# Two score steps side by side on one query tile, a bias in three bf16 parts, an identity made on the chip, and new instruction orders

## The chip, the cores and the metric

The kernel runs on the 8 cores of one Trainium2 chip. Each core takes two of the 16 batch elements (called b=0 and b=1 below) and works alone; nothing is exchanged. The time of a run is the device time of the slowest core in microseconds (us). Shorter is better.

## The reference, cut to what matters

For each batch element (128 tokens, 128 features) four stages follow each other, and every one needs all of the one before it:

```
x = rotate(x, theta, phi)                                  # pairs of features turned by an angle
x = layernorm(x + up(expert(gelu(x @ down_W.T + down_b)))) * gamma + beta
q, k, v = (x2 @ Wq + bq), (x2 @ Wk + bk), (x2 @ Wv + bv)   # x2: layernorm(x), scaled by the timestep
p = softmax(q_h k_h^T / sqrt(8) + bias_h, masked)          # 16 heads of 8 features, bias 128x128 a head
x = x2 + (p v) @ Wo + bo;  x = x + W2 @ gated(W1 @ ln(x) + b1) + b2
h = norm over the tokens(...) * gamma_s + beta_s           # style from a small table
y = x + sum over the top 2 of 8 experts of gate * (relu(h @ w1_e + b1_e) @ w2_e + b2_e)
```

The kernel computes all 8 experts for every token and weighs them with gates, of which six are zero. The products of the experts and of p with v are made of bf16 parts: a float32 operand is split into a high and a low bf16 part, and three products (high x high, low x high, high x low) are added in PSUM.

## The kernel before, in words

Everything is written out by hand: each engine has one list of steps, in the order in which it runs them, and semaphores between them. A step waits only for its own data, but whatever is listed behind a waiting step on the same engine waits too. So the order of the lists is the schedule. The lists stand at the ends of `block.tensor` (TensorE, PE in rows), `block.vector` (VectorE, DVE), `block.scalar` (ScalarE, ACT) and `block.gpsimd` (GpSimd, POOL). `block.sync` issues the loads.

**Zero products.** `filler(bank, n)` (line 752) issues n products of a tile of zeros into a bank that nobody reads. They stand in TensorE's list where it would otherwise wait. They come in three widths: 11 of 512 columns at the very start, 82 of 256 and 68 of 128.

**Front (0 to 17 us).** `vec` holds angles and indices, DVE reduces the angles to sines' range (lines 1179 to 1217), ACT takes the sines, DVE builds the turned down-weights (`down_cosine`, `down_rotated`) and the rotation matrices (`rotation_cosine`, `rotation_whole`, from an identity and a pair-swapped identity that the load `turn` brings), POOL multiplies the adapter's experts with one-hots (`picked`, line 386). TensorE then runs `adapter_down`, `adapter_residual`, `adapter_up`; layernorms follow, and x2T, the input of attention, is made by `modulated`.

**Attention (17 to 42 us).** Eight steps s: four heads each (32 feature rows of q and k), s = 0 to 3 for b=0 and 4 to 7 for b=1. Before, `scores(s)` (line 889) multiplies all 128 rows of `q_g[b, g]`, in which only the 32 rows of group g are not zero, with `k_bd`, 512 columns, float32, which is two records of the trace. `q_g` is filled by four `queries` on ACT for b=0, and by `query` on ACT and `padded` on POOL for b=1. Each step then goes on: `maxima` (DVE, subtracts from the bias and finds row minima, line 1347), `exps` (ACT, line 583), `transposes` (PE), `turned_high` (ACT), `turned_low` (DVE), `context` (PE). Between the steps stand the splits of the expert weights (`weights_high` on ACT, `weights2_high` on DVE, `weights_low` and `weights2_low` on POOL), and b=0's further way: `attention_out`, `turn_ff`, `ff_up`, `ff_down`, `turn_style`. `ff_bias` (line 940) adds the bias of the gated layer as a product of 4 rows, float32.

**Tail of b=0 (42 to 48 us).** `turn_style(0)`, `style_centred(0)`, `mixture_in(0)`, `mixture_low(0)` give hT, with which `router(0)` and the experts begin.

**Experts (48 to 75 us).** 16 units (8 experts for each b), each `expert_up` and `expert_down` of 12 bf16 products of 128 columns, with `hidden`, `hidden_high`, `hidden_low` and `gated_sum` on ACT, DVE and POOL between.

Of the kernel before, what the change touches and what calls it, by code (L numbers as in the profile page):

```python
# [13 lines left out]
ALU = mybir.AluOpType  # L14
# [12 lines left out]
HG = 4  # L27
# [9 lines left out]
E = 8  # L37
# [15 lines left out]
def table(*columns):  # L53
# [10 lines left out]
    ("idx", 3 * NB), ("angle", 2 * NB), ("offset", 3 * NB), ("freq", 1), ("turned_sign", 1), ("iota_p", 1), ("e16", 4), ("down_b", 1),  # L64
    ("b_scale", 1), ("b_shift", 1), ("bq", 1), ("bk", 1), ("bv", 1), ("bo", 1), ("b2", 1), ("g2", 1), ("beta2", 1), ("ln_g", 1), ("ln_b", 1),
    ("group4", GROUPS), ("hyp_b1", 1), ("hyp_b2", 1), ("sty_b1", 1), ("sty_g", 1), ("sty_b", 1), ("head4", HG))

MAT, NMAT = table(
    ("adapt_w", 128), ("rep_a", A), ("down_w", A), ("down_swap", A), ("ident", 128), ("swap", 128),
# [11 lines left out]
PIECES = (("vec", "VEC", None, None, 128), ("early", "MAT", "adapt_w", "ident", 128), ("turn", "MAT", "ident", "gamma_rows", 128), ("sml", "SML", None, None, A + 1),  # L81
# [21 lines left out]
def build(nc, xT, bias, mask, flat, experts, out):  # L103
    with ExitStack() as ctx:
# [31 lines left out]
        ident = mat("ident")  # L136
        ident_bf = sb("ident_bf", [128, 128], BF16)
        maskneg = sb("maskneg", [128, T], BF16)
        idle = sb("idle", [128, 512], BF16)
# [5 lines left out]
        red = [sb(f"red{n}", [128, 3 * NB]) for n in range(8)]  # L145
        trig = sb("trig", [128, 3 * NB])
# [28 lines left out]
        q_g, q_sb = sb("q_g", [128, NB, GROUPS, S]), sb("q_sb", [128, S])  # L175
# [44 lines left out]
        ADDED = ()  # L220

# [59 lines left out]
        p_idle, p_ones, p_bf, p_mask, p_hid1, p_eps = [sem(n) for n in ("p_idle", "p_ones", "p_bf", "p_mask", "p_hid1", "p_eps")]  # L281
        p_dve, p_pool = sem("p_dve"), sem("p_pool")
        p_red, p_sin, p_cos, p_step, p_emb_e, p_emb_d, p_emb = [sem(n) for n in ("p_red", "p_sin", "p_cos", "p_step", "p_emb_e", "p_emb_d", "p_emb")]
        p_zero = sem("p_zero")
        p_picked, p_hots, p_passed, p_wsel, p_bsel, p_wsel_sb = [sem(n) for n in ("p_picked", "p_hots", "p_passed", "p_wsel", "p_bsel", "p_wsel_sb")]
        p_wcomb, p_wcomb_sb, p_wsel0 = sem("p_wcomb"), sem("p_wcomb_sb"), sem("p_wsel0")
# [10 lines left out]
        s_qT, s_kbd, s_vst, s_v_low = sem("s_qT"), sem("s_kbd"), sem("s_vst"), sem("s_v_low")  # L297
# [41 lines left out]
        def _(sp):  # L339
            load(sp, "vec")  # L340
            sp.dma_start(x_sb[:, :, :].rearrange("p b s -> p (b s)"), xT).then_inc(s_x, 16)
            load(sp, "turn")
# [23 lines left out]
        def _(pool):  # L366
# [7 lines left out]

            step(pool.memset(neghalf[:, :], -0.5))
            pool.memset(eps_one[:, :], LN_EPS).then_inc(p_eps, 1)
# [5 lines left out]
            for b in range(NB):  # L382
                ins = pool.tensor_scalar(onehot4v[:, :, b], vec("e16"), idp[:, b:b + 1], None, ALU.is_equal)
            step(ins)
            pool.wait_ge(s_piece["early"], 16)
            pool.tensor_tensor(picked[:, :, :, :],
                               mat("adapt_w").rearrange("p (j a) -> p j a", j=4).unsqueeze(2).to_broadcast([128, 4, NB, A]),
                               onehot4v[:, :, :].unsqueeze(3).to_broadcast([128, 4, NB, A]), ALU.mult).then_inc(p_picked, 1)
            pool.wait_ge(s_piece["turn"], 16)
            pool.tensor_copy(ident_bf[:, :], ident).then_inc(p_bf, 1)  # L390
# [3 lines left out]
            pool.tensor_scalar(ln_g2[:, :], vec("ln_g"), vec("ln_g"), None, ALU.mult).then_inc(p_vectors, 1)  # L394

# [32 lines left out]
            def padded(b):  # L428
                pool.wait_ge(s_query, 1)
                pool.tensor_tensor(q_g[:, b, :, :], q_sb[:, :].unsqueeze(1).to_broadcast([128, GROUPS, S]),  # L430
                                   vec("group4").unsqueeze(2).to_broadcast([128, GROUPS, S]), ALU.mult).then_inc(s_qT, GROUPS)

# [1323 lines left out]
```

## Time and profile before

| what | value |
|---|---|
| three runs | 79.80, 80.14, 80.47 us; median 80.14 us |
| the profiled execution's own time | 79.8 us |
| its span, first to last instruction of the slowest core | 77.2 us |
| so outside of the span | 2.6 us |
| TensorE busy | 72.0 us (93%) |
| VectorE, ScalarE, GpSimd busy | 58.8, 53.4, 41.7 us |

The spans of the eight cores go from 76.4 to 77.2 us. In the rows below a line gives the start in us from the beginning of the span, the time it covers, the engine, the line of the kernel, the operation, out<-in by the names of the program, partitions and elements, and a count; in square brackets stands the idle time of the engine ahead of it and what ended it. TensorE's products are pipelined: of two that follow each other the distance between their starts is what one costs, and the time given for one (its pipeline included) is longer.

### The profile page before, as it was taken

How to read it: one execution, taken by the hardware profiler on the slowest of the kernel's cores; microseconds unless marked ns; L12 is line 12 of the kernel's file. 1: busy time of each engine (PE TensorE's matmuls, PEld its weight loads, DVE VectorE, ACT ScalarE, POOL GpSimd, SP SyncE). 2: the span in 40 equal slices, each digit the busy share in tenths (PEclk: the TensorE clock that was granted, in tenths of full speed). 3: DMA queues.
4: the chain of work that ended last, by engine and by line, in shares of the span. 5: the costliest groups of instructions: out<-in, count | busy, mean ns of one | idle time of the engine just before them, and what ended most of it. 6: DMA issues, size and time to landing. Idle time of an engine off the chain costs nothing.

```text
span 77.1 us, 2330 instructions; the slowest of 8 cores (76.4 to 77.2 us)
## 1 busy us (share of the span) xinstructions
PE 72.0 (93%) x825; PEld 57.8 (75%) x825; DVE 58.8 (76%) x236; ACT 53.4 (69%) x146; POOL 41.7 (54%) x61
## 2 busy tenths in 40 slices
PE   3999999969999999999999999999999999979960
PEld 1327778754379985368979987998999999869940
DVE  3898559866969568877996588569699888799940
ACT  0627564499999897978995323799879889855300
POOL 3338047006600789992599789991992608441400
PEclk9999999999999999999999999999999999999999
DMA  0839999989999996100000000000000000010001
GB/s 14 178 109 256 269 283 323 247 276 318 324 338 368 361 304 221 38 4 0 0 9 0 0 0 0 0 9 0 0 4 9 0 0 0 0 43 0 0 0 38
DMA packets 3751, 8.37 MB, mean 109 GB/s; under 512 B 691, under 2 KB 2068, under 8 KB 3740
## 3 DMA queue, kind: packets, MB, share of 16 engines
q1 hardware_dynamic: 3552, 8.08, 34.2%
q10 hardware_dynamic: 188, 0.14, 0.8%
q8 instruction: 6, 0.10, 0.5%
q14 instruction: 5, 0.04, 0.2%
HBM read 8.09 MB, written 0.13 MB: 107 GB/s over the span
## 4 chain that ended last, share of the span: by engine, by line
PE 93%; DVE 2%; issue 1%
PE bank L752 24%; PE bank L889 9%; PE bank L1004 5%; PE bank L900 5%; PE bank L988 5%; PE bank L1006 5%; PE bank L990 5%; PE bank L989 5%; PE bank L1005 5%; PE bank L940 3%; PE bank L947 3%; PE bank L876 2%; PE bank L954 2%; PE bank L972 1%; PE bank L914 1%; PE bank L915 1%
## 5 line engine op out<-in xcount | busy, mean ns | idle before, releaser
L752 PE MATMUL bank<-idle 128*128 128x256 bf16 (+2 forms) x161 | 21.3, 274 | 1.2 <-DVE idle L1164 1.2
L752 PEld LDWEIGHTS bank<-idle 128*128 128x128 bf16 x161 | 13.2, 101 | 5.0 <-issue 2.8
L426 POOL TENSOR_TENSOR w_low<-w_sb,w_high 128x512 bf16<-128x512 f32 x8 | 9.6, 1205 | 7.9 <-DVE w_high L1465 7.9
L439 POOL TENSOR_TENSOR hide_low<-hide,hide_high 128x512 bf16<-128x512 f32 x8 | 9.2, 1158 | 8.2 <-ACT hide_high L647 8.1
L1004 PE MATMUL bank<-w_high,hide_high 128*128 128x128 bf16 x64 | 11.2, 219 | 0.6 <-DVE acc L1497 0.6
L1006 PE MATMUL bank<-w_high,hide_low 128*128 128x128 bf16 x64 | 11.2, 219 | 0.0
L1005 PE MATMUL bank<-w_low,hide_high 128*128 128x128 bf16 x64 | 11.2, 219 | 0.0
L988 PE MATMUL bank<-hT_high,w_high 128*128 128x128 bf16 x64 | 11.1, 219 | 0.0
L990 PE MATMUL bank<-hT_high,w_low 128*128 128x128 bf16 x64 | 11.1, 219 | 0.0
L989 PE MATMUL bank<-hT_low,w_high 128*128 128x128 bf16 x64 | 11.1, 219 | 0.0
L640 ACT ACTIVATE hide<-bank,mat_sb 128x128 f32<-128x128 f32 x32 | 9.1, 366 | 2.6 <-PE bank L990 1.5
L647 ACT ACTIVATE hide_high<-hide 128x512 bf16<-128x512 f32 x16 | 9.3, 630 | 1.4 <-DVE hide L1478 1.3
L583 ACT ACTIVATE probs<-negs,negmax 128x128 f32<-128x128 f32 x32 | 9.9, 390 | 0.0
L422 POOL TENSOR_TENSOR w_low<-w_sb,w_high 128x512 bf16<-128x512 f32 x8 | 9.3, 1187 | 0.3 <-ACT w_high L555 0.3
L889 PE MATMUL bank<-k_bd,q_g 128*128 128x512 f32 x16 | 8.2, 602 | 0.6 <-DVE k_bd L1330 0.6
L1347 DVE CUSTOM_DVE_ANT_0 negs<-bank,bias_sb 128x128 f32<-128x128 f32 x32 | 7.3, 287 | 1.2 <-PE bank L889 0.9
L1486 DVE SCALAR_TENSOR_TENSOR hide_low<-hide,hide_high 128x512 bf16<-128x512 f32 x8 | 7.2, 913 | 0.8 <-ACT hide_high L647 0.8
L1362 DVE TENSOR_TENSOR pT_low<-bank,pT_high 128x512 bf16<-128x512 f32 x8 | 5.4, 686 | 2.2 <-ACT pT_high L589 2.0
L1004 PEld LDWEIGHTS bank<-w_high,hide_high 128*128 128x128 bf16 x64 | 6.2, 98 | 1.1 <-issue 0.7
L988 PEld LDWEIGHTS bank<-hT_high,w_high 128*128 128x128 bf16 x64 | 6.3, 99 | 0.5 <-issue 0.3
L1497 DVE SCALAR_TENSOR_TENSOR acc<-bank,gates,acc 128x128 f32<-128x128 f32 x16 | 5.5, 346 | 1.4 <-PE bank L1006 1.3
L989 PEld LDWEIGHTS bank<-hT_low,w_high 128*128 128x128 bf16 x64 | 6.3, 98 | 0.0
(208 smaller groups left out, 177.0 us busy)
## 6 DMA issues: line engine op xcount, KB each, us to landing
w_sb<-in_experts SPq DMA_DIRECT2D x8, 512.0 KB, 15.4
bias_sb<-in_bias SPq DMA_DIRECT2D x4, 512.0 KB, 9.6
mat_sb<-in_flat SPq DMA_DIRECT2D x1, 516.0 KB, 13.8
mat_sb<-in_flat SPq DMA_DIRECT2D x3, 128.0 KB, 4.7
mat_sb<-in_flat SPq DMA_DIRECT2D x1, 192.0 KB, 5.4
mat_sb<-in_flat SPq DMA_DIRECT2D x1, 144.0 KB, 4.9
x_sb<-in_xT SPq DMA_DIRECT2D x1, 128.0 KB, 2.5
out<-acc SPq DMA_DIRECT2D x2, 64.0 KB, 2.2
```

The costliest lines, as they stand in the source:

```text
L422: pool.tensor_tensor(w1_low[:, e, :], w_sb[:, e, 0:FF], w1_high[:, e, :], ALU.subtract).then_inc(s_w_low, 1)
L426: pool.tensor_tensor(w2_low[:, e, :], w_sb[:, e, FF:], w2_high[:, e, :], ALU.subtract).then_inc(s_w2_low, 1)
L583: ins = act.activation(probs[:, b, h, :], negs[:, g, j, :], ACT.Exp, scale=-1.0, bias=negmax[:, b, h:h + 1])
L647: act.activation(hide_high[:, slot, :], hide[:, slot, :], ACT.Copy if on_act(n) else ACT.Relu).then_inc(s_high, 1)
L752: pe.matmul(bank, idle[:, 0:128], idle[:, 0:bank.shape[1]], start=True, stop=True)
L889: pe.matmul(score_bank(s)[:, :], q_g[:, b, g, :], k_bd[:, b, :, :].rearrange("p j k -> p (j k)"), start=False, stop=True).then_inc(s_score, 1)
L988: pe.matmul(bank[:, col], w1_high[:, e, col], hT_high[:, b, :], start=True, stop=False)
L989: pe.matmul(bank[:, col], w1_high[:, e, col], hT_low[:, b, :], start=False, stop=False)
L990: ins = pe.matmul(bank[:, col], w1_low[:, e, col], hT_high[:, b, :], start=False, stop=True)
L1004: pe.matmul(down_bank(n), hide_high[:, slot, tok], w2_high[:, e, col], start=(c == 0), stop=False)
L1005: pe.matmul(down_bank(n), hide_high[:, slot, tok], w2_low[:, e, col], start=False, stop=False)
L1006: ins = pe.matmul(down_bank(n), hide_low[:, slot, tok], w2_high[:, e, col], start=False, stop=(c == FC - 1))
```

## The change

1. **Score products.** `q_g`, `queries` and `padded` go. `query(b)` writes q once to `q_sb[:, b]`. `scores(first)` issues two products, one for each of two steps, on 32 rows of q and k each: steps 0 and 1, 2 and 3, 4 and 5, 6 and 7.
2. **Bias of the gated layer.** POOL splits b1 into three bf16 parts (`bias_split`, six small steps); `ff_bias` issues three bf16 products of 4 rows instead of one float32 product.
3. **Identity.** POOL makes `ident` and `swap` with two `affine_select` from a cleared tile; the load `turn` (128 KB) goes.
4. **Front.** The angle reduction handles one set of angles instead of two; the cosine is taken as the sine of a quarter turn minus the absolute value. `picked` moves from POOL to DVE (`chosen_rows`). DVE's clearing of `q_g` goes, and the tile of zeros is 128 columns wide, repeated for wider products. `inverse_root(0, b)` moves from POOL to ACT, and `biased_out(0)` on ACT goes ahead of attention.
5. **Orders.** All four lists are in a new order, and the zero products are 12 of 512 columns, 43 of 256 and 70 of 128.

```diff
-            def scores(s):
-
-                b, g = divmod(s, GROUPS)
-                pe.wait_ge(s_qT, s + 1 if b == 0 else NB * GROUPS)
-                pe.wait_ge(s_kbd, b + 1)
-                pe.matmul(score_bank(s)[:, :], q_g[:, b, g, :], k_bd[:, b, :, :].rearrange("p j k -> p (j k)"), start=False, stop=True
-                          ).then_inc(s_score, 1)
+            def scores(first):
+
+                for s in SETS[first]:
+                    b, g = divmod(s, GROUPS)
+                    rows = slice(g * GR, (g + 1) * GR)
+                    pe.wait_ge(s_query, b + 1)
+                    pe.wait_ge(s_kbd, b + 1)
+                    pe.matmul(score_bank(s)[:, :], q_sb[rows, b, :], k_bd[rows, b, :, :].rearrange("p j k -> p (j k)"), start=False, stop=True
+                              ).then_inc(s_score, 1)
...
+        SETS = {0: (0, 1), 2: (2, 3), 4: (4, 5), 6: (6, 7)}
...
-                pe.matmul(bank[:, lo * S:hi * S], ffb("b1_rows", FC), ffb("half_chunk", FC, lo * S, (hi - lo) * S), start=True, stop=False)
+                pe.wait_ge(p_split, 2)
+                for k, part in enumerate((b1_high, b1_mid, b1_low)):
+                    pe.matmul(bank[:, lo * S:hi * S], part[:, :], chunk[:, lo * S:hi * S], start=(k == 0), stop=False)
...
+            step(pool.memset(clear[:, :], 0.0))
+            pool.affine_select(ident[:, :], clear[:, :], pattern=[[-1, 128]], compare_op=ALU.not_equal, fill=1.0, base=0,
+                               channel_multiplier=1).then_inc(p_ident, 1)
+            pool.affine_select(swap[:, :].rearrange("p (q r) -> p q r", r=2), clear[:, :].rearrange("p (q r) -> p q r", r=2),
+                               pattern=[[-2, 64], [1, 2]], compare_op=ALU.not_equal, fill=1.0, base=-1,
+                               channel_multiplier=1).then_inc(p_ident, 1)
...
+            def bias_split():
+                b1 = ffb("b1_rows", FC)
+                pool.wait_ge(s_piece["ffb"], 16)
+                pool.tensor_copy(chunk[:, :], ffb("half_chunk", FC)).then_inc(p_split, 1)
+                step(pool.tensor_copy(b1_high[:, :], b1))
+                step(pool.tensor_tensor(b1_rest[0][:, :], b1, b1_high[:, :], ALU.subtract))
+                step(pool.tensor_copy(b1_mid[:, :], b1_rest[0][:, :]))
+                step(pool.tensor_tensor(b1_rest[1][:, :], b1_rest[0][:, :], b1_mid[:, :], ALU.subtract))
+                pool.tensor_copy(b1_low[:, :], b1_rest[1][:, :]).then_inc(p_split, 1)
...
-            queries(0, 0)
-            queries(0, 1)
-            queries(0, 2)
-            queries(0, 3)
+            query(0)
```

Three places show what the new orders do. TensorE, where attention begins, before (L833, L838 and L844 project k, q and v, L825 turns x2's input, L889 are scores, L876 masks, L752 zero products):

```order
L752 MATMUL bank<-idle 128x256 x4
L833 MATMUL bank<-x2T,mat_sb 128x128
L825 MATMUL bank<-mat_sb,nrm 128x128
L838 MATMUL bank<-x2T,mat_sb 128x128
L889 MATMUL bank<-k_bd,q_g 128x512
L876 MATMUL bank<-maskneg,ident_bf 128x512
L844 MATMUL bank<-mat_sb,x2T 128x128
L889 MATMUL bank<-k_bd,q_g 128x512 x2
```

and of the change (L837, L842, L829, L848, L895, L880, L756 in the same roles):

```order
L753 MATMUL bank<-idle 128x256
L837 MATMUL bank<-x2T,mat_sb 128x128
L842 MATMUL bank<-x2T,mat_sb 128x128
L829 MATMUL bank<-ident,nrm 128x128
L848 MATMUL bank<-mat_sb,x2T 128x128
L895 MATMUL bank<-k_bd,q_sb 128x512 x2
L880 MATMUL bank<-maskneg,ident_bf 128x512
L837 MATMUL bank<-x2T,mat_sb 128x128
L756 MATMUL bank<-idle 128x128 x12
```

The scores now come in twos, v is projected ahead of them, and the second k follows at once. TensorE again, from b=0's `turn_style` (L959) to the first expert product (L988), before:

```order
L752 MATMUL bank<-idle 128x256 x4
L959 MATMUL bank<-mat_sb,nrm 128x128
L752 MATMUL bank<-idle 128x256 x4
L920 MATMUL bank<-mat_sb,ctxv 128x128
L854 MATMUL bank<-mat_sb,x2o 128x128
L752 MATMUL bank<-idle 128x256 x5
L925 MATMUL bank<-mat_sb,ctxT 128x128
L752 MATMUL bank<-idle 128x256 x24
L963 MATMUL bank<-mat_sb,hT 128x8
L929 MATMUL bank<-mat_sb,nrm 128x128
L752 MATMUL bank<-idle 128x256 x3
L940 MATMUL bank<-ffb_sb 128x256
```

and of the change (L966 is `turn_style`, L970 the router, L995 the first expert product):

```order
L966 MATMUL bank<-ident,nrm 128x128
L753 MATMUL bank<-idle 128x256 x6
L926 MATMUL bank<-ident,ctxv 128x128
L858 MATMUL bank<-ident,x2o 128x128
L753 MATMUL bank<-idle 128x256 x4
L931 MATMUL bank<-mat_sb,ctxT 128x128
L753 MATMUL bank<-idle 128x256 x6
L970 MATMUL bank<-mat_sb,hT 128x8
L753 MATMUL bank<-idle 128x256 x2
L995 MATMUL bank<-hT_high,w_high 128x128
```

Of 40 zero products of 256 columns on this way 18 are left, and `turn_ff(1)` and its bias have moved behind the first experts. VectorE, from `moments(3, 0)` (L1305) to `ff_normed(0)` (L1310), with `turned_low` (L1362) and `weights2_high` (L1465) between, before:

```order
L1305 BN_AGGR mv<-st 128x2
L1362 TENSOR_TENSOR pT_low<-bank,pT_high 128x512
L1465 CAST w_high<-w_sb 128x512
L1362 TENSOR_TENSOR pT_low<-bank,pT_high 128x512
L1465 CAST w_high<-w_sb 128x512
L1310 TENSOR_SCALAR nrm<-bank,mv,rstd 128x128
```

and of the change (L1374 is `turned_low`, L1322 `ff_normed(0)`):

```order
L1317 BN_AGGR mv<-st 128x2
L1374 TENSOR_TENSOR pT_low<-bank,pT_high 128x512
L1322 TENSOR_SCALAR nrm<-bank,mv,rstd 128x128
L1379 RECIPROCAL rsum<-bank 128x16
L1313 BN_STATS st<-bank 128x6
```

Between the two one `turned_low` is left of two, and no split of w2; three of the eight splits of w2 now stand behind `mixture_low(0)`.

## Rows read from the trace of the kernel before

**Rows 1.** Spans and granted TensorE clock of the cores
```profile
core 7: 77.2 us, clock 1.000
```

**Rows 2.** The page, busy time, share of span and instructions
```profile
PE 72.0 (93%) x825; PEld 57.8 (75%) x825; DVE 58.8 (76%) x236; ACT 53.4 (69%) x146; POOL 41.7 (54%) x61
```

**Rows 3.** The page: chain that ended last, share of the span by engine
```profile
PE 93%; DVE 2%; issue 1%
```

**Rows 4.** Timeline of TensorE: three stretches of zero products
```profile
1.18 4.87 PE L752 MATMUL bank<-idle 128*128 128x512 bf16 x11 [1.18 <-DVE idle L1164]
...
40.58 1.00 PE L752 MATMUL bank<-idle 128*128 128x128 bf16 x15
...
43.82 2.78 PE L752 MATMUL bank<-idle 128*128 128x256 bf16 x24
```

**Rows 5.** Timeline of TensorE: two score steps and what follows
```profile
18.57 1.88 PE L889 MATMUL bank<-k_bd,q_g 128*128 128x512 f32 x4
20.29 0.38 PE L876 MATMUL bank<-maskneg,ident_bf 128*128 128x512 bf16 x1
```

**Rows 6.** Timeline of TensorE, windows 9.5:9.65 and 9.93:10.05, adapter_up
```profile
9.51 0.38 PE L787 MATMUL bank<-wcomb,hid 33*128 33x128 f32 x2
...
9.72 0.28 PE L787 MATMUL bank<-wcomb,hid 33*128 33x128 f32 x2
9.93 0.27 PE L792 MATMUL bank<-onehot_s,sty_sb 32*64 32x2 f32 x2
```

**Rows 7.** Timeline of TensorE: ff_bias and the next transposes
```profile
32.69 0.69 PE L940 MATMUL bank<-ffb_sb 4*128 4x256 f32 x2
33.31 0.66 PE L900 MATMUL bank<-mat_sb,probs 128*128 128x128 f32 x4
```

**Rows 8.** Timelines of DVE, POOL and PE in the front
```profile
3.94 0.59 DVE L1196 TENSOR_TENSOR red<-red 128x4 f32<-128x4 f32 x1
10.03 0.30 DVE L1301 BATCH_NORM_STATS2 st<-bank 128x6 f32<-128x128 f32 x1 [1.18 <-PE bank L787]
...
3.90 0.61 POOL L386 TENSOR_TENSOR picked<-mat_sb,onehot4v 128x256 f32<-128x256 f32 x1
17.41 0.83 POOL L418 TENSOR_SCALAR x2p<-x2T,vec_sb 128x128 f32<-128x128 f32 x1 [3.63 <-DVE x2T L1285]
...
15.81 0.39 PE L833 MATMUL bank<-x2T,mat_sb 128*128 128x128 f32 x2
17.13 1.10 PE L889 MATMUL bank<-k_bd,q_g 128*128 128x512 f32 x2 [0.60 <-DVE k_bd L1330]
```

**Rows 9.** Timeline of ACT in attention; windows, all engines
```profile
16.57 1.51 ACT L562 ACTIVATE q_g<-bank,bq_scaled 32x128 f32<-32x128 f32 x4
...
19.69 3.03 ACT L583 ACTIVATE probs<-negs,negmax 128x128 f32<-128x128 f32 x10
...
17.00:28.40 11.40, 11.26 (x128) 8.39 (x129) 8.63 (x44) 10.90 (x30) 5.09 (x6) 1.00 1.00 331
28.40:42.00 13.60, 13.60 (x136) 9.90 (x135) 11.31 (x53) 11.96 (x33) 11.05 (x13) 1.00 0.13 48
```

**Rows 10.** Timelines of DVE and PE in the tail of b=0
```profile
40.87 0.41 DVE L1310 TENSOR_SCALAR nrm<-bank,mv,rstd 128x128 f32<-128x128 f32 x1
44.02 0.30 DVE L1301 BATCH_NORM_STATS2 st<-bank 128x6 f32<-128x128 f32 x1 [0.73 <-PE bank L925]
45.92 0.83 DVE L1411 TENSOR_TENSOR hT_low<-hT,hT_high 128x128 bf16<-128x128 f32 x1
...
42.15 0.27 PE L959 MATMUL bank<-mat_sb,nrm 128*128 128x128 f32 x1
46.44 0.29 PE L963 MATMUL bank<-mat_sb,hT 128*128 128x8 f32 x2
47.77 0.23 PE L988 MATMUL bank<-hT_high,w_high 128*128 128x128 bf16 x1
```

**Rows 11.** Windows: the experts' stretch (PE, PEld, DVE, ACT, POOL, clock)
```profile
55.00:68.90 13.90, 13.90 (x236) 13.36 (x233) 12.12 (x34) 11.72 (x36) 7.99 (x9) 1.00 0.03 8
```

More of the change, by code:

```diff
@@ L1077, in _ @@
+            transposes(5)
+            context(4)
+            filler(spare(1), 3)
             turn_ff(0)
-            transposes(5)
+            transposes(6)
             ff_bias(1)
@@ L1202, in _ @@
+            at_c3 = mark(dve.scalar_tensor_tensor(three[:, turns], whole[:, turns], -C3, two[:, turns], ALU.mult, ALU.add))
             dve.wait_ge(p_dve, at_big)
             at_n = mark(dve.tensor_scalar(whole[:, steps], big[:, steps], ROUND, None, ALU.subtract))
+            dve.wait_ge(p_dve, at_c3)
+            dve.tensor_scalar(red[7][:, turns], three[:, turns], PI_LO, -PI_LO, ALU.min, ALU.max).then_inc(p_red, 1)
+            dve.scalar_tensor_tensor(red[7][:, others], three[:, turns], -1.0, three[:, turns], ALU.mult, ALU.max).then_inc(p_red, 1)
@@ new lines, in _ @@
+            dve.wait_ge(p_dve, at_n)
+            at_c1 = mark(dve.scalar_tensor_tensor(one[:, steps], whole[:, steps], -C1, ang[:, :], ALU.mult, ALU.add))
+            at_c3 = mark(dve.scalar_tensor_tensor(three[:, steps], whole[:, steps], -C3, vec("offset"), ALU.mult, ALU.add))
+            dve.wait_ge(p_dve, at_c1)
+            at_c2 = mark(dve.scalar_tensor_tensor(two[:, steps], whole[:, steps], -C2, one[:, steps], ALU.mult, ALU.add))
+            at_c = mark(dve.tensor_scalar(idc[:, :], idf[:, 0:NB], 0.0, float(E1 - 1), ALU.max, ALU.min))
@@ L1204, in _ @@
+            dve.wait_ge(p_dve, at_c2)
+            at_sum = mark(dve.tensor_tensor(four[:, steps], two[:, steps], three[:, steps], ALU.add))
             dve.wait_ge(p_dve, at_c)
             at_far = mark(dve.tensor_tensor(beyond[:, :], idf[:, 0:NB], idc[:, :], ALU.subtract))
-            dve.wait_ge(p_dve, at_n)
-            at_c1 = mark(dve.scalar_tensor_tensor(one[:, steps], whole[:, steps], -C1, ang[:, :], ALU.mult, ALU.add))
-            at_c3 = mark(dve.scalar_tensor_tensor(three[:, steps], whole[:, steps], -C3, vec("offset", 2 * NB, NB), ALU.mult, ALU.add))
@@ L1209, in _ @@
-            dve.wait_ge(p_dve, at_c1)
-            at_c2 = mark(dve.scalar_tensor_tensor(two[:, steps], whole[:, steps], -C2, one[:, steps], ALU.mult, ALU.add))
-            dve.tensor_scalar(onehot_v[:, :], idf[0:E1, 0:NB], vec("iota_p", rows=E1), None, ALU.is_equal).then_inc(p_hots, 1)
-            dve.wait_ge(p_dve, at_c2)
-            at_sum = mark(dve.tensor_tensor(four[:, steps], two[:, steps], three[:, steps], ALU.add))
-            dve.tensor_scalar(onehot_e[:, :], idc[0:E1, :], vec("iota_p", rows=E1), None, ALU.is_equal).then_inc(p_hots, 1)
@@ L1595, in _ @@
             route(3, 0)
+            weights2_high(6)
             gate_weights(0)
-            hidden(1)
+            hidden(3)
             gate_sum(0)
```

471 lines of the change are left out of this document (229 added, 242 removed).

## The prediction

> **What bounds the kernel now.** I read the cores first: all eight end within 0.8 us, the slowest in 77.2 us at a granted clock of 1.000 [rows 1]. So no core is throttled, and the span of one stands for all. The page gives TensorE 72.0 us busy, 93% [rows 2], and 93% of the chain that ended last [rows 3]. Read quickly, this is a kernel bound by products. But part of them are zero products, which stand where TensorE would wait: 11 + 82 + 68 of them. From the starts of their neighbours [rows 4], one costs (46.44 - 43.82) / 24 = 0.109 us at 256 columns and (1.00 - 0.22) / 14 = 0.056 us at 128. That is 2.4 GHz. The first eleven cost 4.87 - 0.63 = 4.24 us over ten distances, 0.427 us each at 512 columns, which is 1.2 GHz. Together: 11 x 0.427 + 82 x 0.109 + 68 x 0.056 = 17.4 us, a quarter of the chain.
>
> So TensorE's list is a clock with fixed ticks. It ends when its length ends, as long as data come before their product's turn. Data and list are close now: the list waits for data only at the first score (0.60 us, [rows 8]). Shortening the list alone gives nothing; shortening it and the ways of ACT and VectorE beneath it gives what both have lost. I therefore sum the list and then ask at three places whether the data can follow.
>
> **The list, part by part.**
>
> - *Zero products.* One more of 512 columns, +0.43. 39 fewer of 256, 39 x 0.109 = -4.25. Two more of 128, +0.11. Sum -3.7 us.
> - *Scores.* Two steps take 20.29 - 18.57 = 1.72 us now, 0.43 a record [rows 5]. Whether products on different rows run together the trace shows at `adapter_up`: both have 33 rows, one on rows 0, one on rows 64. Two records start at about 9.51, two at about 9.72, and the next product starts at 9.93 [rows 6]: four records in the time of two. It shows the price too. These records have 128 columns, worth 0.107 at the full-array pace of 0.43 for 512, and are 0.21 apart: on a part of the array the load of the weights, about 0.107, is not hidden. A pair of score steps is then 2 x 0.43 + 2 x 0.107 = 1.07, and 0.07 for the change back: 1.14 us. Four pairs: 4 x (1.14 - 1.72) = -2.3 us. Bounds: -3.4 if the weight loads hide (0.86 a pair), and +1.7 if nothing runs together and every load shows (4 x 0.53 = 2.14 a pair).
> - *ff_bias.* One costs 33.31 - 32.69 = 0.62 us, of which 0.43 are columns [rows 7]. Three bf16 products of 256 columns are 0.33, with three unhidden loads 0.65. I take 0.5: 4 x -0.1 = -0.4 us, bounds -1.2 and +0.1.
> - *Adapter.* `adapter_down` and `adapter_up` ran in pairs; the new order takes them apart, so two records of 0.21 that lay beside two others now stand alone, twice: +0.7 us, between 0 and +0.9.
> - *Experts.* Nothing is removed from their 27 us. `turn_ff(1)`, three zero products and `ff_bias(3)` move in from the tail, two zero products go: no change of the sum.
>
> The list: -3.7 - 2.3 - 0.4 + 0.7 = -5.7 us. The Trainium skill (TensorEngine Tiling, Key Properties) says that a change of tiling mode drains TensorE. The rows bear it out at about 0.1 us a side, and the eight changes around the pairs lie within the bounds above.
>
> **Can the data follow?**
>
> *Front.* VectorE's reduction had a step of 0.59 us (3.94 to 4.53) in the very time in which POOL made `picked` (3.90 to 4.51) [rows 8]. `picked` is on VectorE now, fewer steps come before the last sine, clearing `q_g` goes, and the turned down-weights are built first; `inverse_root(0)` leaves POOL, where it queued. So data come one to two us earlier here, and TensorE's list sets the pace. It stood at the k product at 15.81 [rows 8]. Now: the twelfth product +0.43, started 0.13 earlier since its zeros are cleared sooner; 22 zero products of 256 columns instead of 40 ahead of k, -1.96; of the adapter's +0.7 some +0.5, the rest lies in waits. k at 14.7. From k's start to the first score it is 17.13 - 15.81 = 1.32, k_bd made between, and v now stands ahead of the score, +0.2: first score at 16.2, **-0.9 us**. The identity: an `affine_select` is not in the trace. POOL's nearest row, another 128x128 step, takes 0.83 us [rows 8]; between nothing and that, two of them and the clearing end before 3.5 us, and the first user, behind `picked` on VectorE, comes near 6. Its cost is nothing, up to 1.5 us each.
>
> *Attention.* ACT is busy 10.90 of 11.40 and 11.96 of 13.60 us [rows 9]: this is the engine under TensorE's list. From 17.00 to the first exponential at 19.69 it worked without a pause, so 10.90 + 11.96 - 2.69 = 20.2 us of its work lie behind that point; `biased_out(0)` goes ahead of it, 19.9. Ahead of it four `queries` (1.51 us [rows 9]) become one of 0.4. The first maxima come a pair (1.07) behind the score's start instead of a score (0.86), so exponentials begin 1.8 us behind it, at 18.0 instead of 19.69. TensorE's list from the first score to the last zero products ahead of `context(7)` is 40.58 + 0.83 - 17.13 = 24.3 us [rows 4, 8]; less the pairs (2.3), three `ff_bias` (0.3), one projection that now stands ahead (0.2) and the like, 21.4. ACT's 19.9 fit into it with 1.5 us of air; it had 1.4 to 2.0 before. Walking both lists with these prices I find exponentials and `transposes` within 0.3 us of each other at every step. **-2.9 us**.
>
> *Tail of b=0.* Between 40.87 and 47.77 VectorE waits 0.73 for `attention_out(1)`, TensorE turns at 42.15 what was ready at 40.87 + 0.41, and the router comes at 46.44 and the first expert at 47.77 though hT_low was ready at 45.92 + 0.83 = 46.75 [rows 10]. The new list has 18 zero products for 40 (-2.4) and the first expert ahead of `turn_ff(1)` and its bias (-0.7); VectorE centres before it waits. **-3.1 us**, of which +0.7 come back among the experts.
>
> *Experts.* TensorE is busy 13.90 of 13.90, VectorE 12.12, ACT 11.72 [rows 11]. Three splits of w2 (0.42 each on VectorE, 1.16 on POOL) arrive here. VectorE keeps about 0.5 to 1 us of air in this window. I add 0.3 us for new waits.
>
> By places: -0.9 - 2.9 - 3.1 + 0.7 + 0.3 = -5.9; by the list -5.7. I take -5.9, since the places know the waits. The profiled execution took 79.8 us (span 77.2 and 2.6 outside), so 73.9, span 71.3; it lies 0.34 below the median of 80.14, so **74.2 us**.
>
> **The rivals.**
>
> 1. *Forecast, 0.62:* 73.0 to 75.6 us.
> 2. *Pairs do not run together, 0.11.* The trace shows it for rows 0 and 64, not for neighbouring groups of 32 rows. Each pair then costs 2.14 for 1.14, four times, in a list without air: 74.2 + 4.0 less 0.7 that was wait: 77.5.
> 3. *The covers were cut too far, 0.14.* One engine is late at several places, most likely ACT, whose 20 us of work in attention hardly shrink, or POOL, which holds `bias_split` until the last small load lands and has w2's splits late. A third to a half of the gain of attention and of the tail (6.0) is lost: 76.2 to 77.2 us.
> 4. *TensorE falls to the lower clock, 0.05: slower than before.* The first eleven products ran at 1.2 GHz, the later ones at 2.4 [rows 4], so the clock follows what the engine did. With 39 covers gone and rows of the array idle in the pairs, attention may be too thin. There a product costs double: a stretch of 10 us of list costs 10 us more, 84.2 us. From 7 us on it is slower than before. Against it: the new list is as dense as the old one, since covers go only where waits go. The Trainium skill (TensorE: Matmul & The Clock Gate, Part 1) has the throttled state as the default that activity releases, which is this mechanism.
> 5. *The identity is late, 0.04.* If the selects took 3 us each, `rotation_cosine` would hold the front by 2 us: 76.2 us.
>
> The rest, 0.04, is better than 72.6 or unforeseen.
>
> **Numbers.** The range is 72.6 to 77.6 us: it holds the forecast with the lower bound of the scores, rivals 3 and 5 and about half of rival 2, and leaves some 0.15 out. A measurement of this kernel tells about 1% from no change: faster than 79.3 has 0.91, within 1% 0.04, slower than 80.9 0.05.
>
> **What would show it.** Score records of a pair that start together, twice, and the next product 1.07 to 1.14 us after the first; 1.7 or more would show rival 2. First score at 16.2, first exponential at 18.0, first expert product at 40.9 us instead of 47.77, and the same 27 to 28 us from there to the last product. Idle of TensorE above 2 us in attention would be rival 3. Zero products 0.109 apart everywhere after 6.3 us; 0.21 would be rival 4. The forecast is wrong above all if ACT's exponentials do not start before 19 us, since the tail hangs on them.

## The result and the profile after

The changed kernel takes 77.41 us (median of four executions: 75.22, 75.99, 78.82, 79.16), the kernel before beside it 80.31 us. The ratio is 0.942, 95% interval 0.931 to 0.954, about 75.7 us; it is that of the two faster executions, since in the two others the slowest core ran at a lower clock for longer. How often the clock falls turned out to be part of the result, so I read each core by itself.

The cores of the profiled execution: span in us, and mean granted clock of TensorE.

```profile
core 0: 71.7 us, clock 1.000
core 1: 72.2 us, clock 0.995
core 2: 77.3 us, clock 0.912
core 3: 71.6 us, clock 1.000
core 4: 72.7 us, clock 1.000
core 5: 71.8 us, clock 1.000
core 6: 77.3 us, clock 0.912
core 7: 73.7 us, clock 0.999
```

Before, all eight lay within 0.8 us [rows 1]. Now there are three groups: four cores at 71.6 to 72.2, two at 72.7 and 73.7, two at 77.3. The page is that of core 2, the slowest (busy time, the span in 40 slices, and the chain by engine):

```profile
PE 72.6 (94%) x793; PEld 56.9 (74%) x793; DVE 56.7 (73%) x235; ACT 53.1 (69%) x147; POOL 43.0 (56%) x64
PE   4989999998999999999999999999999997999960
PEclk9999985555555999999999999999999999999999
PE 87%; DVE 6%; DMA 3%; issue 1%
```

Against [rows 2, 3] TensorE seems to have lost nothing, 72.6 us for 72.0. The clock row tells why: from slice 7 to 13 it is granted half speed.

**An undisturbed core, core 3**, TensorE and (17.95) ACT: start, time covered, operation.

```profile
16.25 1.13 PE L895 MATMUL bank<-k_bd,q_sb 32*128 32x512 f32 x4
17.31 0.39 PE L880 MATMUL bank<-maskneg,ident_bf 128*128 128x512 bf16 x1
17.95 1.28 ACT L584 ACTIVATE probs<-negs,negmax 128x128 f32<-128x128 f32 x4
28.23 0.28 PE L947 MATMUL bank<-chunk,b_high 4*128 4x256 bf16 x1
28.35 0.27 PE L947 MATMUL bank<-chunk,b_mid 4*128 4x256 bf16 x1
28.45 0.27 PE L947 MATMUL bank<-chunk,b_low 4*128 4x256 bf16 x1
28.65 0.55 PE L906 MATMUL bank<-ident,probs 128*128 128x128 f32 x3
41.36 0.23 PE L995 MATMUL bank<-hT_high,w_high 128*128 128x128 bf16 x1
68.77 0.22 PE L1013 MATMUL bank<-w_high,hide_low 128*128 128x128 bf16 x1
```

A pair of scores takes 17.31 - 16.25 = 1.06 us where two took 1.72 [rows 5]; it is as long as two records, not four. `ff_bias` takes 28.65 - 28.23 = 0.42 where it took 0.62 [rows 7]. First score, exponential, expert product and last product stand at 16.25, 17.95, 41.36 and 68.77.

**Core 2** does the same up to 11 us. TensorE there, and its windows of 7.8 to 11.3 and 11.3 to 25 us (columns: length, busy time of PE, PEld, DVE, ACT, POOL with counts, granted clock, DMA share, GB/s):

```profile
0.98 4.47 PE L753 MATMUL bank<-idle 128*128 128x512 bf16 x12 [0.98 <-DVE idle L1168]
5.82 0.19 PE L761 MATMUL bank<-onehot_v,sml_sb 16*32 16x2 f32 x2 [0.37 <-DVE onehot_e L1226]
8.30 0.49 PE L784 MATMUL bank<-nrm,x_sb 128*128 128x128 f32 x2
8.72 0.27 PE L796 MATMUL bank<-onehot_s,sty_sb 32*64 32x2 f32 x2
8.92 0.48 PE L791 MATMUL bank<-wcomb,hid 33*128 33x128 f32 x2
9.34 0.49 PE L784 MATMUL bank<-nrm,x_sb 128*128 128x128 f32 x2
9.66 0.27 PE L753 MATMUL bank<-idle 128*128 128x256 bf16 x1
9.87 0.48 PE L791 MATMUL bank<-wcomb,hid 33*128 33x128 f32 x2
11.03 1.24 PE L753 MATMUL bank<-idle 128*128 128x256 bf16 x6
7.80:11.30 3.50, 3.50 (x22) 2.45 (x22) 2.15 (x11) 2.55 (x7) 0.88 (x1) 1.00 1.01 294
11.30:25.00 13.70, 13.49 (x59) 9.10 (x58) 7.43 (x38) 7.88 (x27) 2.08 (x3) 0.50 0.96 313
```

Six zero products take 0.83 us on core 3 and 1.24 here, the clock falling inside. From 11.30 to 24.96 us it is half: 13.65 us, after which the core is 5.6 us late. Before the fall TensorE is busy 3.50 of 3.50 us, and core 3, which did not fall, has 3.50 too. Busy time in these 3.5 us does not tell them apart. Something earlier may: on all four cores that fell near 11 us in the profiles of the change, of e1 and of e3 (below), the twelve products at the start cover 4.33 to 4.51 us, so the clock rose at about the same moment there, and TensorE then waited 0.34 to 0.58 us for `onehot_e`. Of the 20 other cores of these profiles one lies within that duration, and it did not wait; a core of e6 with both (4.35 and 0.55 us) did not fall. I saw this only in the rows and did not test it.

**Core 7** is not slowed by the clock (0.999). POOL and VectorE there, and a wait of TensorE between 16 and 44 us (total, times, longest) that core 3 does not have:

```profile
24.15 0.60 POOL L404 CAST chunk<-ffb_sb 4x512 bf16<-4x512 f32 x1 [2.98 <-DMA ffb_sb<-in_flat]
27.77 3.38 POOL L437 TENSOR_TENSOR w_low<-w_sb,w_high 128x512 bf16<-128x512 f32 x3
28.23 3.20 DVE L1477 CAST w_high<-w_sb 128x512 bf16<-128x512 f32 x1
31.35 0.28 DVE L1359 CUSTOM_DVE_ANT_0 negs<-bank,bias_sb 128x128 f32<-128x128 f32 x1
PE bank L919 <- DVE pT_low L1374: 1.7, 1, 1.7
```

POOL waits 2.98 us for the bias rows (1.23 on core 3), so its three subtractions, back to back, meet VectorE's cast of w2. That cast takes 0.42 us alone and 3.20 here, and the maxima behind it come 2.6 us later than on core 3 (28.75), and with them `turned_low`, for which TensorE waits. On core 4 (1.85 us of waiting) it takes 2.07 us. Core 3 has the same row of subtractions, 1.5 us earlier:

```profile
26.27 3.58 POOL L437 TENSOR_TENSOR w_low<-w_sb,w_high 128x512 bf16<-128x512 f32 x3
28.25 0.58 DVE L1477 CAST w_high<-w_sb 128x512 bf16<-128x512 f32 x1
```

There the cast began near the end of the second subtraction and was let in ahead of the third, and the row is 0.2 us longer. So what counts is where in the row the cast falls. On core 4 it came during the second too, 0.4 us earlier in the row, and was not let in; what decides that the rows do not show.

### The profile page after: what moved, and what is told of

Read it like the earlier page. It is cut to its first block, busy times and chain, and to the rows that moved or that the text cites. A ratio compares the mean times of both kernels' runs of the same rounds, so it can differ in the third digit from the quotient of the medians.

```text
span 77.3 us, 2268 instructions; the slowest of 8 cores (71.6 to 77.3 us)
## 1 busy us (share of the span) xinstructions
PE 72.6 (94%) x793; PEld 56.9 (74%) x793; DVE 56.7 (73%) x235; ACT 53.1 (69%) x147; POOL 43.0 (56%) x64
## 4 chain that ended last, share of the span: by engine, by line
PE 87%; DVE 6%; DMA 3%; issue 1%
PE bank L753 9%; PE bank L895 7%; PE bank L756 6%; PE bank L906 5%; PE bank L1011 5%; PE bank L995 5%; PE bank L1013 5%; PE bank L1012 5%; PE bank L997 4%; PE bank L996 4%; PE bank L880 3%; DMA vec_sb<-in_flat 3%; PE bank L954 3%; PE bank L961 2%; PE bank L947 2%; PE bank L848 1%
## 5 line engine op out<-in xcount | busy, mean ns | idle before, releaser
L753 PE MATMUL bank<-idle 128*128 128x256 bf16 (+1 forms) x55 | 13.0, 366 | 1.0 <-DVE idle L1168 1.0
L449 POOL TENSOR_TENSOR hide_low<-hide,hide_high 128x512 bf16<-128x512 f32 x8 | 10.9, 1373 | 4.7 <-ACT hide_high L648 4.7
L1011 PE MATMUL bank<-w_high,hide_high 128*128 128x128 bf16 x64 | 11.4, 219 | 0.6 <-DVE acc L1509 0.6
L1013 PE MATMUL bank<-w_high,hide_low 128*128 128x128 bf16 x64 | 11.4, 219 | 0.0
L1012 PE MATMUL bank<-w_low,hide_high 128*128 128x128 bf16 x64 | 11.4, 219 | 0.0
L995 PE MATMUL bank<-hT_high,w_high 128*128 128x128 bf16 x64 | 11.3, 220 | 0.0
L996 PE MATMUL bank<-hT_low,w_high 128*128 128x128 bf16 x64 | 11.3, 219 | 0.0
L997 PE MATMUL bank<-hT_high,w_low 128*128 128x128 bf16 x64 | 11.3, 219 | 0.0
L753 PEld LDWEIGHTS bank<-idle 128*128 128x128 bf16 x55 | 6.2, 120 | 4.7 <-issue 2.6
L995 PEld LDWEIGHTS bank<-hT_high,w_high 128*128 128x128 bf16 x64 | 6.3, 98 | 0.6 <-issue 0.2
L1374 DVE TENSOR_TENSOR pT_low<-bank,pT_high 128x512 bf16<-128x512 f32 x8 | 5.5, 685 | 1.1 <-ACT pT_high L590 0.9
L997 PEld LDWEIGHTS bank<-hT_high,w_low 128*128 128x128 bf16 x64 | 6.3, 98 | 0.0
L1012 PEld LDWEIGHTS bank<-w_low,hide_high 128*128 128x128 bf16 x64 | 6.3, 98 | 0.0
## 6 DMA issues: line engine op xcount, KB each, us to landing
w_sb<-in_experts SPq DMA_DIRECT2D x8, 512.0 KB, 15.3
```

The costliest lines, as they stand in the source:

```text
L449: pool.tensor_tensor(hide_low[:, slot, :], hide[:, slot, :], hide_high[:, slot, :], ALU.subtract).then_inc(s_low_pool, 1)
L753: pe.matmul(bank.rearrange("p (r c) -> p r c", c=128), idle[:, :], idle[:, :].unsqueeze(1).to_broadcast([128, bank.shape[1] // 128, 128]), ...
L995: pe.matmul(bank[:, col], w1_high[:, e, col], hT_high[:, b, :], start=True, stop=False)
L996: pe.matmul(bank[:, col], w1_high[:, e, col], hT_low[:, b, :], start=False, stop=False)
L997: ins = pe.matmul(bank[:, col], w1_low[:, e, col], hT_high[:, b, :], start=False, stop=True)
L1011: pe.matmul(down_bank(n), hide_high[:, slot, tok], w2_high[:, e, col], start=(c == 0), stop=False)
```

## The experiments

In all of them a core counts as *fallen* when its mean granted clock is under 0.985; *undisturbed* are the others. "Median span" is that of the undisturbed cores. It is 76.9 to 77.0 us for the kernel before, none of whose 240 cores fell in the 30 executions beside the experiments, and 72.1 us for the change, of whose 32 cores 8 fell.

**e1_full_rows.** The change, with the scores on all 128 rows:

```diff
-q_sb[rows, b, :], k_bd[rows, b, :, :]
+q_sb[:, b, :], k_bd[:, b, :, :]
```

It leaves out the choice of the group's rows.

> The changed kernel with each score product on all 128 rows of q and k instead of its 32, nothing else moved. It leaves out the choice of a group's rows, so it computes the sum over the four groups. In the changed kernel's trace a pair costs 1.06 us from its start to the next product. Theory (pairs are worth what their records say, and TensorE's list has no air in attention): a pair of full products costs 1.72 again, four pairs +2.6 us, and an undisturbed core's span goes from 71.7 to about 74. Rival (the exponentials on ScalarE set the pace and the pairs are covered by it): under +0.7 us, since only the latency of the first score counts. The granted clock should fall less often if thin pairs are what lowers it, and as often as before if the front is.

Measured: 77.46 us, ratio 0.958 (0.950 to 0.967), median span 74.2, 4 of 32 cores fallen. In the profiled execution the seven undisturbed cores stand at 74.1 to 74.7. Core 0, TensorE:

```profile
16.75 1.88 PE L895 MATMUL bank<-k_bd,q_sb 128*128 128x512 f32 x4
18.47 0.38 PE L880 MATMUL bank<-maskneg,ident_bf 128*128 128x512 bf16 x1
```

Four records now take 1.72 for 1.06, and four times 0.66 is 2.64; from the first score to the first expert product it is 27.5 us for 25.1. The pairs' gain reaches the path almost whole. On the clock it decides nothing: 4 of 32 fell for 8 of 32, and the core that fell in the profile (at 11.0 us) did so ahead of any pair.

**e2_front_cover and e3_ffb_early** repair one suspected place each. The front's zero products (256 columns) in e2:

```diff
 combined()
+filler(P[7][:, 0:256], 1)
 adapter_residual(0)
 style_first()
+filler(P[7][:, 0:256], 2)
 adapter_up(0)
 adapter_residual(1)
-filler(P[7][:, 0:256], 1)
+filler(P[7][:, 0:256], 3)
 adapter_up(1)
-filler(P[7][:, 0:256], 3)
+filler(P[7][:, 0:256], 5)
 style_hidden()
-filler(P[7][:, 0:256], 6)
+filler(P[7][:, 0:256], 4)
```

In e3 `load(sp, "ffb")` stands right behind the load of the mask, not last.

> The changed kernel with seven more zero products of 256 columns among the adapter's products (one behind combined, two ahead of adapter_up(0), two more ahead of adapter_up(1), two more behind it) and two fewer behind style_hidden. Theory (TensorE's clock falls on some cores because the stretch from 7.8 to 10.3 us has only small products on parts of the array): no core, or almost none, shows a granted clock under 0.99 after its first rise, where the changed kernel showed 2 of 8 cores in its profile; undisturbed cores get longer by 0.3 to 0.7 us (72.0 to 72.4), and the slowest core of a run falls below 73.5. Rival (the clock falls for reasons outside of the kernel, or because of the pairs later on): the share of cores with a fall stays at one or two of eight.

> The changed kernel with the 24 KB load of the bias rows issued right behind the mask instead of last but six. Theory (on cores 4 and 7 GpSimd stood waiting for this load until 22.8 and 24.0 us, so its three subtractions of the expert weights came in one row at 27.8 and VectorE's cast of w2_high, which needs the port that the two share, took 2.07 and 3.20 us instead of 0.59): GpSimd starts the split of the bias at about 21.4 on every core, no cast ahead of maxima(1, 6) takes over 1 us, and every core without a fall of its clock ends at 71.5 to 72.0 us, where cores 4 and 7 took 72.7 and 73.7. Rival (the collision comes from elsewhere, the order of the loads does not matter): spans of such cores keep spreading up to 73.7. The falls of the clock stay as often as they are.

Measured: e2 75.02 us, ratio 0.935 (0.929 to 0.940), 1 of 32 cores fallen, but undisturbed ones still up to 73.5 (median 72.6). e3 77.23 us (73.9 to 79.31): 4 of 32 cores fell; the other 28 lie between 71.2 and 72.2, so the cores at 72.7 and 73.7 are gone, and no cast beyond 1.4 us is left. So the early load ends the collision. That the cover holds the clock rests here on 1 of 32 for 8 of 32; e5 and e6 repeat it.

**e4_before_thin_tail.** The kernel before with 6 for 24 zero products ahead of `router(0)`.

> The kernel before with 6 zero products of 256 columns ahead of router(0) instead of 24; nothing else. This asks whether cutting covers alone gives what the tail gained. Theory (data decide, covers only fill): hT_low is ready at 46.75 and the first expert product came at 47.77, so 18 x 0.109 = 1.96 us of list give at most 1.0 us back: span 76.2 instead of 77.2, ratio about 0.987, and TensorE waits about 1 us at the router or the first expert. Rival (the list is the bound everywhere, data are early): the full 1.96 us, ratio 0.975.

Measured: 80.48 us, ratio 1.004 (1.000 to 1.008). The undisturbed cores gain 0.6 us (median 76.3) of the 18 x 0.109 = 2.0 that were taken out: data set this place before, and the router now waits for hT (core 0):

```profile
45.34 0.39 PE L963 MATMUL bank<-mat_sb,hT 128*128 128x8 f32 x2 [0.73 <-DVE hT L1405]
```

And 11 of 32 cores fell, in the profiled execution at 47.6 and 48.1 us, and span 78.3 to 78.8, so that neither expected ratio came (0.987, 0.975). Cutting covers alone gains little and costs clock.

**e5_cover_and_early and e6_light_cover** join the two repairs. e5 is e2 plus the early load. e6 moves zero products instead of adding them: 1, 2, 3, 3 and 2 in the five places of the diff above, 11 in all where the change has 10 and e2 has 15.

> The changed kernel with both repairs at once: the zero products of e2_front_cover in the front and the load of the bias rows right behind the mask, as in e3_ffb_early. Theory: the changed kernel loses its last microseconds in two separate places. Cores fall to the lower clock behind the thin stretch of the front (8 of 32 cores there, 1 of 32 with the cover), and the cast of w2_high waits behind POOL where the bias rows land late (cores of 72.7 and 73.7 us; 71.2 to 72.2 with the early load). Together: at most 3 of the 48 cores or so fall, the others span 71.5 to 72.5 us (71.6 of e3 and 0.4 for the longer front), the slowest of eight 72.4, and with the 1.8 us outside of the span 74.2 us, ratio 0.925. Rival 1, falls are chance and the cover only met a good moment: 4 to 12 of the cores fall as before, the median is 75.5 to 77 us. Rival 2, the two repairs collide (the early load pushes POOL's splits into the time of the covers): cores of 73 us again without a fall, 74.8 us.

> As e5_cover_and_early, but with the zero products of the front only moved, not added: one behind the combined weights, two behind style_first, two more behind adapter_residual(1), four fewer behind style_hidden; net +1 of 256 columns against the changed kernel, where e5 has +5. Theory: what decides the fall is how much work TensorE has among the small products of 7.8 to 10.3 us, not how many products the front has in all, so few cores fall (0 to 4 of 48) and the front is 0.4 us shorter than e5: cores 71.2 to 72.0, the run 73.7 to 73.9 us, ratio 0.92. Rival: the number of zero products in the whole front decides; then the falls come back, 6 to 12 of 48 cores, and the median is 75.5 to 77 us.

Measured: e5 74.65 us, ratio 0.932 (0.929 to 0.935); e6 74.55 us, ratio 0.931 (0.928 to 0.934). No core of 96 fell. The median spans are 72.6 and 72.4, so the expected 0.4 us between the two is 0.1 to 0.2, and the times lie 0.45 (e5) and 0.65 to 0.85 us (e6) above the expected ones. In the front it counts for the clock where zero products stand, not how many there are.

**e7_thin_front** goes the other way: none behind `adapter_residual(1)` and `adapter_up(1)`, 3 for 6 behind `style_hidden`, with the early load.

> The opposite dose: the changed kernel with the early load, and seven zero products of 256 columns fewer in the front (none behind adapter_residual(1) and adapter_up(1), three instead of six behind style_hidden). Theory (a thinner front lets the clock fall on more cores): over half of the cores fall, 17 or more of 32, near 11 us, many of them for the long stretch of 13.7 us; slowest core 77 to 78 us, the run 78.5 to 80 us, so nearly as slow as the kernel before. Cores without a fall would be 70.8 to 71.6. Rival (falls do not depend on the cover): 4 to 8 of 32 cores as in the changed kernel, and the undisturbed cores gain 0.3 to 0.7 us.

Measured: 79.79 us. 17 of 48 cores fell, 14 of them to 0.933 or below; each of the six executions has at least one. The undisturbed cores stay at 71.7: the front gains nothing. Share and time went the way of the theory, though "over half" was too much. In the profiled execution the page's core 7 fell in the front, and cores 0 and 3 fell at 29.7 and 30.2 us, so attention is near the edge too, and not all falls of e7 belong to the front.

```profile
PEclk9999999555557999999999999999999999999999
```

The front's dose in one table; the second column counts zero products between the combined weights and the last `adapter_up`. The falls are counted wherever they came, since only the profiled execution shows the place, and e7 also has fewer zero products behind `adapter_up` and `style_hidden`. So the step from 1 to 6 is well shown, that from 0 to 1 is not. The kernel before differs in its order too; e9 to e11, below, build on e6:

| kernels | there | cores fallen |
|---|---|---|
| e7 | 0 | 17 of 48 |
| the change, e1, e3 | 1 | 16 of 96 |
| before | 3 | 0 of 240 |
| e2, e5, e6, e9, e11 | 6 | 1 of 208 |
| e10 | 6 | 4 of 40, all in one execution, on one die |

**e8_before_pairs.** The kernel before with paired scores and nothing else:

```diff
-q_g[:, b, g, :], k_bd[:, b, :, :]
+q_g[g * GR:(g + 1) * GR, b, g, :], k_bd[g * GR:(g + 1) * GR, b, :, :]
```

and the eight calls in the order (0,1), (2,3), (4,5), (6,7), masks ahead of their pair.

> The kernel before with the score products alone changed: each takes only the 32 rows of its group from q_g and k_bd, and they stand in pairs (0,1), (2,3), (4,5), (6,7); nothing else of the orders, the loads or the zero products changes. Theory of the prediction (shortening TensorE's list without shortening what lies beneath it gives little, since the data set the pace behind it): the 2.6 us of the list that the pairs are worth in the changed kernel mostly turn into waits: 0 to 1.0 us faster, 79.1 to 80.2 us, ratio 0.988 to 1.0. Rival (the list alone sets the pace): 2.6 us faster, 77.6 us, ratio 0.967. If the later scores of the moved steps arrive too late for ACT it may also be up to 0.5 us slower. Pairs themselves: two records start together, the pair costs 1.06 us.

Measured: 83.18 us, 3 us slower than before where at most 0.5 was expected. 22 of 32 cores fell. The other ten have a median of 76.2, 0.7 to 0.8 us less than before: this is the part that I expected. The page's clock row (core 2) and the waits of TensorE on core 0 from 17 to 48 us (total, times, longest):

```profile
PEclk9999999999579999855599999999999999999999
PE bank L889 <- DVE k_bd L1330: 0.6, 1, 0.6
PE bank L925 <- ACT ctxT L594: 0.5, 1, 0.5
PE bank L900 <- ACT probs L583: 0.5, 1, 0.5
PE bank L876 <- DVE negmax L1347: 0.2, 1, 0.2
```

The kernel before has only the first of these. The shorter scores became waits, and the clock fell in attention (on core 0 at 32.4 us, on five of the others at 19.5 to 20.5): here was the fourth rival of the prediction, in the place it named.

**e12_pairs_filled** puts zero products behind each pair of e8, 2.7 us in all.

> e8_before_pairs (the kernel before with paired scores, 22 of 32 cores fell to the lower clock, 83.2 us) with zero products behind each pair, 6 of 256 columns and three times 12 of 128, together 6 x 0.109 + 36 x 0.056 = 2.7 us, which is what the pairs took out of the list. Theory: the falls come from the waits that took the place of the shorter scores (0.22 to 0.8 us each, at 19.3, 29.6 and 30.8 us of e8), so with covers there none or few cores fall (0 to 4 of 32), and the time is that of the kernel before again, 79.6 to 80.4 us, ratio 0.995 to 1.005. Rival: the pairs themselves, in which a product uses a quarter of the array's rows, let the clock fall; then at least 12 of 32 cores fall as in e8 and the run is at 82 us or more.

Measured: 80.61 us, ratio 1.005 (1.002 to 1.0075), no core of 56 fallen. So paired scores can stand at full clock if the list around them is full. The wait ahead of L925 is still there (0.5 us), so this one alone does not do it either. Which of waits, idle rows or their sum decides is open. The median span is 78.2, 1.2 us more than before, not the same: `exps` start 2.9 us behind the first score instead of 2.57.

**e9_eleven_wide.** e6 with 11 for 12 zero products of 512 columns at the start. Where the clock rises late these hold `adapter_down`. e6, core 3:

```profile
0.98 5.30 PE L753 MATMUL bank<-idle 128*128 128x512 bf16 x12 [0.98 <-DVE idle L1170]
6.51 0.60 PE L779 MATMUL bank<-x_sb,down_rot 128*32 128x128 f32 x2
```

> e6_light_cover with 11 instead of 12 zero products of 512 columns at the start. Theory: on the cores where TensorE's clock rises only at about 6 us, the twelve products end at 6.28 us and hold adapter_down until 6.51, while its data are there 2.9 to 3.2 us behind vec, at 5.6 to 6.0; these cores are the slowest of a run (72.5 to 72.9, against 71.5 to 72.0 where down starts at 5.5 to 6.0). One product less lets them start 0.3 to 0.43 us earlier and changes nothing on the others: slowest cores 72.3 to 72.5, the run 74.2 us, ratio 0.927. Rival: the clock rises by what TensorE has done, one product less lets it rise later or fall again: adapter products at half clock, cores above 73 us or below clock 0.985, 74.6 us or more.

Measured: 74.17 us, ratio 0.926 (0.924 to 0.929), no core of 40 fallen, median span 72.0, slowest 72.6. Core 5, the slowest of its profile:

```profile
0.98 4.88 PE L753 MATMUL bank<-idle 128*128 128x512 bf16 x11 [0.98 <-DVE idle L1170]
6.16 0.64 PE L779 MATMUL bank<-x_sb,down_rot 128*32 128x128 f32 x2
```

0.35 us earlier, as expected. This version beats both kernels.

**e10_tail_covers.** e6 with 22 zero products of 256 columns more in the tail, 40 for 18.

> e6_light_cover with the tail of b=0 as long as before: 22 zero products of 256 columns more (13 instead of 6 behind turn_style(0), 21 instead of 6 ahead of router(0)), so 40 for 18. Theory of the prediction, that the list sets the tail once the data come early: 22 x 0.109 = 2.4 us more, 76.9 us. Rival: in the changed kernel the data set the tail (VectorE's centring, hT_low), the covers stand in waits: 0 to 1.0 us more, 74.6 to 75.6 us. Between them: first expert product at 41.4 to 42.5 plus what is not hidden.

Measured: 76.99 us, ratio 0.959 (0.955 to 0.963), median span 74.7 for 72.4, so 2.3 us, of which 0.5 lie among the experts (27.93 us from the first to the last product for 27.41). TensorE and VectorE on core 4:

```profile
40.86 2.46 PE L753 MATMUL bank<-idle 128*128 128x256 bf16 x21
41.65 0.29 DVE L1425 TENSOR_TENSOR hT_low<-hT,hT_high 128x128 bf16<-128x128 f32 x1
43.52 0.22 PE L995 MATMUL bank<-hT_high,w_high 128*128 128x128 bf16 x1
```

hT_low is there at 41.94, and the experts wait 1.6 us for the list. One execution of the five took 83.05 us with all four cores of one die at 0.862 to 0.935. I have no cause for it: the front is that of e6, and the tail has all of the covers of before.

**e11_bias_f32.** e6 with `ff_bias` as one float32 product again:

```diff
-for k, part in enumerate((b1_high, b1_mid, b1_low)):
-    pe.matmul(bank, part, chunk, start=(k == 0), stop=False)
+pe.matmul(bank, ffb("b1_rows", FC), ffb("half_chunk", FC, lo * S, (hi - lo) * S), start=True, stop=False)
```

> e6_light_cover with ff_bias as one float32 product of 4 rows again instead of three bf16 ones; POOL's splitting of b1 still runs. Theory: the trace of before has 0.62 us a piece, that of the changed kernel 0.43 between the starts and about 0.1 for the load ahead, so 0.1 to 0.2 us more for each of four pieces, 0.4 to 0.8 us in all where the list is the clock: 75.0 to 75.3 us, ratio against before 0.936 to 0.941. Rival: the pieces stand where TensorE waits anyhow, 0 to 0.2 us more.

Measured: 75.21 us, ratio 0.939 (0.937 to 0.941), median span 72.9, so 0.5 to 0.7 us more than e6, 0.12 to 0.17 a piece. The piece on core 0:

```profile
28.46 0.69 PE L946 MATMUL bank<-ffb_sb 4*128 4x256 f32 x2
29.09 0.66 PE L906 MATMUL bank<-ident,probs 128*128 128x128 f32 x4
```

0.63 us between the starts, 0.42 in the change.

## Why the prediction was right, and where it was not

The forecast was 74.2 us. The ratio gives 75.7, the median 77.4, both within the range. For the median that is in part luck: it lies 3.2 us above the forecast and 0.2 below the upper bound, which was drawn for rivals 2, 3 and 5, and not for the fallen clock that set it. The undisturbed cores follow most of the forecast's steps; two things it held for unlikely or small set the slowest core.

- **Scores, -2.3 us: right.** The pair costs 1.06 us; 1.07 was the price read from `adapter_up`, and the 0.07 for the change back did not show, so the change of mode has no price of its own in this trace. e1: 2.1 to 2.7 us. Neighbouring groups of 32 rows run together like rows 0 and 64. Rival 2 is out.
- **ff_bias, -0.4: a little small.** 0.42 for the expected 0.5; e11: 0.5 to 0.7.
- **Zero products.** In the tail the 22 are worth their 2.4 us (e10: 2.3), but only once the data come earlier (e4: 18 of them in the kernel before, 0.6 for 2.0 us). The prediction's sentence that shortening the list alone gives nothing is borne out by e4 and by e8's undisturbed cores (0.7 of 2.6 us).
- **By places.** Predicted first score 16.2, exponential 18.0, expert product 40.9, then 27 to 28 us: core 3 has 16.25, 17.95, 41.36, and 27.41 to the last product. But the front's -0.9 was measured against core 7, with 17.13 the latest of eight (16.30 to 17.13). The change's undisturbed cores lie at 16.25 to 16.84, so the front gave 0.2 us by the medians (16.65 and 16.45). The k product came 0.5 us earlier (15.3 and 14.8), but from it to the first score it is 1.65 us for the expected 1.5 and the 1.32 of before. On the late ones the twelfth wide product, a term of +0.43 that the prediction had, holds `adapter_down` (e9). From the first score to the first expert product 30.6 us became 25.1, -5.5 for -6.0, and behind it 26.5 became 27.4, +0.9 for +1.0.
- **Identity: nothing, right.** The selects take 0.29 and 0.70 us and end at 2.13. Rival 5 is out.
- **The 2.6 us outside the span: missed.** They are 1.79 to 1.86 in the change. So 0.8 us of the gain lie where the sum had none. In the span the undisturbed cores gained 77.0 - 72.1 = 4.9 us, not 5.9, of which the early load brings back 0.5 (e3: median 71.6). The two misses nearly cancel.
- **Rival 3, POOL with a late `bias_split`: came true on two of eight cores** of the profiled execution, at +1 and +2 us. The prediction had the late load and the late splits; what it lacked is how they cost: not by w2's parts coming late, but by VectorE standing still. A smaller case was in the rows of before: hT_low takes 0.83 us [rows 10], 0.29 in e10. The Trainium skill (SBUF — State Buffer, Who interferes with whom) says that VectorE in some modes and GpSimd share a port pair that one holds for a whole instruction while the other blocks. The trace agrees, and goes beyond: on core 7 the cast stood until the third of three subtractions had ended, while on core 3 it was let in between two.
- **Rival 4, the lower clock: right in kind, wrong in place, extent and price.** I put it into attention, on all cores, at 10 us. 8 of 32 cores fell, those of the profiled execution in the front, and it cost 5.6 us for a stretch of 13.65 us at half clock, and 1.8 us for 3.41 (core 3 of e3, 73.4 for 71.6). The step that failed is the argument against it, "the new list is as dense as the old one, since covers go only where waits go". In the front the covers went from among small products on parts of the array (33 rows, or 32 and 64, in the rows of core 2). By busy time the list was as dense (3.50 of 3.50 us), and still 8 cores fell; e6 and e7 changed nothing but zero products there (beside the early load, with which alone 4 of 32 fell), and the falls went or grew. The Trainium skill (TensorE: Matmul & The Clock Gate, Terms) puts the loss of such a stretch at half its length, by which I estimate 6.8 and 1.7 us here; measured 5.6 and 1.8.

So the slowest core, which the metric takes, was a fallen one in every execution of the change. With the cover moved and the bias rows loaded early (e6) the slowest core is the forecast's kernel: 74.55 us, and 74.17 with one wide product less.

## What to carry to other kernels

A zero product has two tasks: it keeps a place in the list, and it holds the clock. Take them out where the list makes ready data wait, but leave them among small products, and look at the granted clock of every core in several executions before and after, since one fallen core of eight sets the time. Where a late load shifts an engine's work, ask which other engine it will then meet, not only who waits for its result.

## What the runs showed of the hardware that I had not expected

- **The clock falls on single cores, with TensorE busy in all of the 3.5 us ahead.** Cores of the same program in the same execution fell or did not (8 of 32), in the profiled executions of the change, e1 and e3 at 11.0 to 11.4 us, for 3.4 or 13.65 us. In the kernel before with 18 zero products fewer in the tail 11 of 32 fell, in the profile behind the first experts' start, with waits of 0.73 and 0.30 us ahead.
- **A 0.42 us cast took 3.20 us** behind three GpSimd subtractions that ran back to back, and 2.07 us behind two; near the end of the second of such a row it took 0.58.
- **Time outside the span has two values.** It is 2.3 to 3.0 us in the kernel before and 2.5 to 2.8 in e8, both with 2330 instructions on the page; in the other kernels 1.73 to 1.89, with fewer (e4, 2294) and more (e12, 2414). The latter are the kernel before but for zero products and, in e12, the paired scores, so the change's loads and engines' work are not the cause. What is, is open.
